# Normalised tokens of the third batch on: split into two 16-bit pieces and transposed by one DMA a batch instead of TensorE transposes

**Profile.** One profiled execution on the slowest core, in us unless ns is written; L12 is line 12 of the kernel. 1 busy time (PEld: TensorE's weight loads), 2 busy tenths in 40 slices (PEclk: granted clock), 3 DMA queues, 4 the chain that ended last, 5 costly groups with the idle time before them and its releaser, 6 DMA issues.

```text
span 729.7 us, 21738 instructions
## 1 busy us (share of the span) xinstructions
PE 696.7 (95%) x7404; PEld 589.1 (81%) x7404; DVE 612.0 (84%) x2252; ACT 592.3 (81%) x1938; POOL 472.6 (65%) x606
## 2 busy tenths in 40 slices
PE   4888999999999999999999999999999999999997
PEld 2677888878788888888888878888888887878886
DVE  7888479788979888888888897888888979888875
ACT  4544588888989898988898889888898988888962
POOL 5356457675766667676767676766676766666753
PEclk9999999999999999999999999999999999999999
DMA  5420429675866776797659676978577957787460
GB/s 176 133 86 16 146 49 227 132 172 113 203 132 157 158 174 132 139 180 180 146 117 218 116 171 143 178 157 175 117 178 121 207 113 166 133 174 145 88 117 15
DMA packets 247177, 103.97 MB, mean 142 GB/s; under 512 B 203780, under 2 KB 241156, under 8 KB 247068
## 3 DMA queue, kind: packets, MB, share of 16 engines
q1 hardware_dynamic: 247068, 102.60, 66.1%
HBM read 31.27 MB, written 20.97 MB: 72 GB/s over the span
## 4 chain that ended last, share of the span: by engine, by line
PE 65%; DVE 18%; issue 8%; ACT 4%; POOL 3%; DMA 1%; DVEq 0%; SPq 0%; POOLq 0%; ACTq 0%
PE gu L868 30%; PE acc L868 15%; PE so L868 5%; PE m L868 5%; PE so L1008 4%; PE r_ps L868 3%; DVE chain L760 3%; DVE probs L747 3%; DVE inter L773 2%; DVE i_hi L780 2%; DVE chain L754 2%; POOL p_pieces L378 2%; ACT probs L508 1%; DVE moved L608 1%; ACT w_hi L444 1%
## 5 line engine op out<-in xcount | busy, mean ns | idle before, releaser
L371 POOL TENSOR_TENSOR i_lo<-inter,i_hi 128x256 f16<-128x256 f32 x256 | 183.8, 718 | 237.9 <-DVE i_hi L780 194.8
L868 PE MATMUL gu<-xT_hi,w_hi 128*128 128x256 f16 x1024 | 280.5, 274 | 12.1 <-DVE inter L773 8.2
L508 ACT ACTIVATE probs<-probs,nmax 128x128 f32<-128x128 f32 (+1 forms) x512 | 230.0, 450 | 63.2 <-DVE nmax L747 60.1
L868 PE MATMUL gu<-xT_lo,w_hi 128*128 128x256 f16 x1024 | 280.0, 273 | 0.0
L868 PE MATMUL gu<-xT_hi,w_lo 128*128 128x256 f16 x1024 | 280.0, 273 | 0.0
L747 DVE CUSTOM_DVE_ANT_0 probs<-so,mask 128x128 f32<-128x128 f32 (+1 forms) x512 | 176.9, 351 | 74.4 <-PE so L868 64.5
L378 POOL TENSOR_TENSOR p_pieces<-probs,p_pieces 128x384 f16<-128x384 f32 x256 | 233.8, 915 | 5.4 <-ACT p_pieces L444 2.1
L444 ACT ACTIVATE p_pieces<-probs 128x384 f16<-128x384 f32 x256 | 131.4, 513 | 3.9 <-ACT probs L508 0.4
L868 PE MATMUL acc<-w_hi,i_hi 128*128 128x256 f16 x480 | 130.9, 273 | 1.3 <-POOL i_lo L371 0.9
L868 PE MATMUL acc<-w_lo,i_hi 128*128 128x256 f16 x480 | 130.8, 273 | 0.0
L868 PE MATMUL acc<-w_hi,i_lo 128*128 128x256 f16 x480 | 130.8, 273 | 0.0
(11 more groups left out here) (93 smaller groups left out, 949.9 us busy)
## 6 DMA issues: line engine op xcount, KB each, us to landing
q_rows<-q_pieces SPq DMA_DIRECT2D x16, 512.0 KB, 3.5
k_rows<-k_pieces SPq DMA_DIRECT2D x32, 256.0 KB, 3.4
q_stack<-q_rows SPq DMA_DIRECT2D x16, 512.0 KB, 4.4
k_stack<-k_rows SPq DMA_DIRECT2D x32, 256.0 KB, 4.1
x_in<-x SPq DMA_DIRECT2D x16, 256.0 KB, 3.4
x_res<-x SPq DMA_DIRECT2D x16, 256.0 KB, 4.3
out<-o_sb SPq DMA_DIRECT2D x15, 256.0 KB, 3.0
pk<-packed SPq DMA_DIRECT2D x8, 384.0 KB, 4.6
```

The source lines that it names most:

```text
L371: nc.gpsimd.tensor_tensor(i_lo[:, n % 4, :], inter[:, n % 3, :], i_hi[:, n % 4, :], ALU.subtract).then_inc(i_split, 1)
L508: op = nc.scalar.activation(probs[:, h % PROBS, c0:c1], probs[:, h % PROBS, c0:c1], ACT.Exp, bias=nmax[:, h % 4, t:t + 1], scale=-1.0, acc ...
L868: op = nc.tensor.matmul(out_, w, moving, start=begin and j == 0, stop=end and j == len(terms) - 1, skip_group_check=loose)
```

**Starting point.**

| | before |
|---|---|
| time, median of 3 runs | 731.25 us (729.74 to 731.37) |
| time of the profiled execution | 731.46 us |
| span of the profiled execution | 729.7 us |
| TensorE matmul (PE) busy | 696.7 us (95%) |
| TensorE weight load (PEld) busy | 589.1 us (81%) |
| VectorE (DVE) busy | 612.0 us (84%) |
| ScalarE (ACT) busy | 592.3 us (81%) |
| GpSimd (POOL) busy | 472.6 us (65%) |
| DMA queue of the program, share of 16 engines | 66.1% |
| chain of waits that ended last, by engine | PE 65%, DVE 18%, issue 8%, ACT 4%, POOL 3%, DMA 1% |

**Computes.**

```python
xn = _layernorm(x)                                  # x: 16 x 256 x 256
# attention
q = (xn @ Wq).reshape(B, S, H, hd); kv_latent = xn @ Wkv
k = (kv_latent @ Wk).reshape(B, S, H, hd); v = (kv_latent @ Wv).reshape(B, S, H, hd)
mask = (ki <= qi) & ((qi - ki < 128) | (ki < 16))
attn = softmax(where(mask, einsum('bqhd,bkhd->bhqk', q, k) * hd ** -0.5, min))
attention = einsum('bhqk,bkhd->bqhd', attn, v).reshape(B, S, D) @ Wo
# feed-forward; Wg, Wu, Wd are dequantised from 4-bit codes and scales
gate, up = xn @ Wg.T, xn @ Wu.T
inter = gelu_tanh(gate) * up
return x + attention + inter @ Wd.T
```

**Patch.** From the third batch on (b > 1) ScalarE and VectorE split the normalised tokens before they are transposed: they read `xn` in SBUF and write both pieces into `x_pieces`, with a permutation of the features in the addresses of what they write. In slot `TOKENS[b] + 2` SyncE then issues one DMA transpose (128 rows by 1024 16-bit columns) from `x_pieces` into `xT_both`, which holds both pieces. The four TensorE transposes of these 14 batches are gone. TensorE waits for the DMA (`xT_loaded`) where it first reads the tokens; the waits for the buffer of three batches earlier move from ScalarE to SyncE. `pT` shares its memory with `pk` and `sc`, which are used in the first slots alone.

```diff
--- before.py
+++ after.py
@@ -135,8 +135,10 @@
         zero = sb("zero", [P, 1])
         rstd = sb("rstd", [P, TT])
         xn = sb("xn", [P, TT, D])
-        xT_hi = sb("xT_hi", [P, 3, KT, S], F16)
-        xT_lo = sb("xT_lo", [P, 3, KT, S], F16)
+
+        x_pieces = sb("x_pieces", [P, 2, KT, TT, P], F16)
+        xT_both = sb("xT_both", [P, 3, 2, KT, S], F16)
+        xT_hi, xT_lo = xT_both[:, :, 0], xT_both[:, :, 1]
 
         A_WQ, A_WKV, A_WK, A_WV, A_WO, A_END = 0, 512, 768, 1024, 1280, 1792
         aw = sb("aw", [P, A_END])
@@ -157,7 +159,6 @@
         probs = sb("probs", [P, PROBS, 3 * P])
 
         p_pieces = sb("p_pieces", [P, PAIRS, 2, 2 * 3 * P], F16)
-        pT = sb("pT", [P, KEPT, 2 * 3, P], F16)
         rowsum = sb("rowsum", [P, 2, TT, H])
         rrow = sb("rrow", [P, TT, H])
 
@@ -172,8 +173,11 @@
         i_lo = sb("i_lo", [P, 4, S], F16)
         ffn = sb("ffn", [P, 3, TT * D])
         o_sb = sb("o_sb", [P, TT * D])
-        pk = sb("pk", [P, IN_FLIGHT, 3 * S], I32)
-        sc = sb("sc", [P, IN_FLIGHT, 3 * S])
+
+        shared = sb("shared", [P, 6 * 3 * S])
+        pk = shared[:, 0:9 * S].bitcast(I32).rearrange("p (c n) -> p c n", n=3 * S)
+        sc = shared[:, 9 * S:18 * S].rearrange("p (c n) -> p c n", n=3 * S)
+        pT = shared[:, 0:12 * S].bitcast(F16).rearrange("p (h c q) -> p h c q", h=KEPT, q=P)
 
         sc_rows, give = sc[0:SPREAD * P // 16, SPREAD - 1, :], spread[0:SPREAD * P // 16, 0:SPREAD * P]
         moved = sb("moved", [P, 2, 3 * S], I32)
@@ -207,6 +211,7 @@
         x_loaded, res_loaded = [sem("x_loaded0"), sem("x_loaded1")], sem("res_loaded")
         bn_done, aggr_done, stats_ready = sem("bn_done"), sem("aggr_done"), sem("stats_ready")
         rstd_done, xn_ready = sem("rstd_done"), sem("xn_ready")
+        xT_loaded = [sem("xT_loaded0"), sem("xT_loaded1")]
         x_transposed, x_hi_done, x_split = sem("x_transposed"), sem("x_hi_done"), sem("x_split")
         lat_done, lat_hi_done, lat_split = sem("lat_done"), sem("lat_hi_done"), sem("lat_split")
         q_done, q_hi_done, q_split = sem("q_done"), sem("q_hi_done"), sem("q_split")
@@ -291,6 +296,15 @@
                 sp.dma_start_transpose(pT[:, h % KEPT:h % KEPT + 2, :, :].rearrange("p h c q -> p (h c) q"),
                                        p_pieces[:, m % PAIRS].rearrange("p h n -> p (h n)")).then_inc(pT_loaded[m % PAIRS], 16)
 
+            def transpose_tokens(b):
+
+                sp.wait_ge(x_split, b + 1)
+                if b > 2:
+                    sp.wait_ge(gu_done, last_step(b - 3) + 1)
+                    sp.wait_ge(q_done, b - 2)
+                sp.dma_start_transpose(xT_both[:, b % 3].rearrange("p a t (c s) -> p (a t c) s", c=TT),
+                                       x_pieces[:, :, :, :, :].rearrange("p a t c d -> p (a t c d)")).then_inc(xT_loaded[b % 2], 16)
+
             def load_residual(b):
                 if b > 0:
                     sp.wait_ge(ffn_done, b)
@@ -307,6 +321,8 @@
                 if n in (4, 7, 11):
                     load_chunk({4: 5, 7: 6, 11: 7}[n])
                 for b in range(B):
+                    if b > 1 and n == TOKENS[b] + 2:
+                        transpose_tokens(b)
                     if b > 1 and n == TOKENS[b - 2] + 2:
                         load_tokens(b)
                     if n == {0: 24, 1: 35, 2: 40}.get(b, STEPS * b + 5):
@@ -358,7 +374,10 @@
 
                 pool.wait_ge(rstd_done, b + 1)
                 if b > 0:
-                    pool.wait_ge(x_transposed, b)
+                    if b < 3:
+                        pool.wait_ge(x_transposed, b)
+                    else:
+                        pool.wait_ge(x_split, b)
                 nc.gpsimd.tensor_scalar(xn[:, t, :], x_in[:, b % 2, t, :], nm[:, t:t + 1], rstd[:, t:t + 1],
                                         ALU.add, ALU.mult).then_inc(xn_ready, 1)
 
@@ -452,9 +471,12 @@
                 hi_piece(aw_hi[:, c0:c1], aw[:, c0:c1], UP, aw_hi_done)
 
             def tokens_hi(b):
-                if b > 2:
-                    act.wait_ge(gu_done, last_step(b - 3) + 1)
-                    act.wait_ge(q_done, b - 2)
+                if b > 1:
+                    if b > 2:
+                        act.wait_ge(xT_loaded[(b - 1) % 2], 16 * ((b - 1) // 2))
+                    act.wait_ge(xn_ready, TT * (b + 1))
+                    hi_piece(x_pieces[:, 0].rearrange("p t c d -> p c d t"), xn[:, :, :].rearrange("p c (d t) -> p c d t", t=KT), 1.0, x_hi_done)
+                    return
                 act.wait_ge(x_transposed, b + 1)
                 hi_piece(xT_hi[:, b % 3], m[:, :].rearrange("p (t s) -> p t s", t=KT), 1.0, x_hi_done)
 
@@ -663,6 +685,10 @@
 
             def tokens_lo(b):
                 dve.wait_ge(x_hi_done, b + 1)
+                if b > 1:
+                    lo_piece(x_pieces[:, 1].rearrange("p t c d -> p c d t"), xn[:, :, :].rearrange("p c (d t) -> p c d t", t=KT),
+                             x_pieces[:, 0].rearrange("p t c d -> p c d t"), 1.0, x_split)
+                    return
                 lo_piece(xT_lo[:, b % 3], m[:, :].rearrange("p (t s) -> p t s", t=KT), xT_hi[:, b % 3], 1.0, x_split)
 
             def latent_lo(b):
@@ -881,7 +907,7 @@
 
             def m_free(n):
 
-                for done, uses in ((x_split, used(TOKENS, n)), (lat_split, used(LATENT, n)), (q_split, used(LATENT, n - QUERIES)),
+                for done, uses in ((x_split, used(TOKENS[:2], n)), (lat_split, used(LATENT, n)), (q_split, used(LATENT, n - QUERIES)),
                                    (k_split, used(LATENT, n - KEYS)), (v_split, 2 * used(LATENT, n - VALUES))):
                     if uses > 0:
                         pe.wait_ge(done, uses)
@@ -903,7 +929,14 @@
                         op = nc.tensor.transpose(m[:, S * t + P * tt:S * t + P * tt + P], xn[:, tt, t:D:KT], ident[:, :])
                 op.then_inc(x_transposed, 1)
 
+            def tokens_ready(b):
+                if b < 2:
+                    pe.wait_ge(x_split, b + 1)
+                else:
+                    pe.wait_ge(xT_loaded[b % 2], 16 * (b // 2))
+
             def latent(b):
+                tokens_ready(b)
                 if b == 0:
                     pe.wait_ge(aw_ready, 1)
                 m_free(LATENT[b])
@@ -950,7 +983,7 @@
             def gate_up(n):
                 b, i = STEP[n]
                 if i == 0:
-                    pe.wait_ge(x_split, b + 1)
+                    tokens_ready(b)
                 if b < 2:
                     pe.wait_ge(w_ready, i // 2 + 1)
                 if n > 2:
@@ -1052,7 +1085,7 @@
                 if n < STEPS * B:
                     attention_of(n)
                 for b in range(B):
-                    if b > 0 and n == TOKENS[b]:
+                    if b == 1 and n == TOKENS[b]:
                         transpose_tokens(b)
                     if n == LATENT[b]:
                         latent(b)
```

**After the run.** The kernel now needs 5.8% more time.

The changed kernel takes 773.48 us (median of 4 runs, 771.63 to 776.3) against 731.31 us: the ratio is 1.0583, with a 95% interval of 1.0555 to 1.0611. It is 42 us slower; the forecast of 732 us missed by far.

A forecast was written before the change was run, and what follows sets the result against it. TensorE, busy for 95% of the span, was taken to bound the kernel nearly everywhere. From 731.3 us, 6 us of removed transposes came off and 7 us of DMA stalls were added: 732 us, range 725 to 739 us.

The forecast's parts named there:

- the splitting keeps its size: Splits on ScalarE and VectorE: same size as before, so the same cost to a tenth of a microsecond.
- the transposes hold TensorE for 7 us in 14 batches: Four TensorE transposes removed per batch: 14 x 0.5 = 7 us, of which some 6 us should come through.
- the last three batches have no room for the DMA: DMA between split and first reader: only two, three and two slots there, so TensorE stalls 6 to 8 us together.
- 2.4 had been expected: Batches 13 and 15: TensorE stands still 2.4 us in each, waiting for the DMA.
- 1.5 to 2.5: Batch 14: a stall of 1.5 to 2.5 us, with one slot more but a pair of heads queued ahead.
- the gain is given back in the last three batches: Whole kernel: 731.3 - 6 + 7 = 732 us, stalls in the last three batches cancelling the removed transposes.
- a slow landing of the DMA under load: Last three batches: a 6.5 us landing makes each stall 5 us, 740 us; slower by over 0.3% had 0.42.
- the 3.3 us assumed: DMA transpose of the tokens: estimated to land 3.3 us after issue.

**Why the prediction was wrong.**

**The main cause.** The changed kernel is 42 us slower, and 32.5 us of it come from the order in which the two splitting instructions go through the 16-bit pieces: each 2-byte element lies about 512 bytes from the one before. For 512 elements a partition they take 2486 ns on ScalarE and 2435 ns on VectorE, where the kernel before took 597 and 681 ns. With the order of the elements turned round (read from the 32-bit tokens with a hop of 8 bytes, written in a row) they took 660 and 682 ns, and the kernel 741.0 us in place of 773.5. With the order kept, and a layout in which the two elements of a pair are neighbours, they took 616 and 682 ns, and the kernel 741.95 us in its one run. So it is the hop in the pieces and not the order of reading the tokens. VectorE also reads the high piece with this hop; for it, writing and reading were not told apart.

The price is not the engines' own time alone. Both work for several streams in a fixed order, and the row maximum of the scores waits behind the split; TensorE's waits for VectorE (row maximum and gated product) were 15.5 us before, 36.3 us in the changed kernel and 15.7 us with the order turned round. The clock comes on top. Between the second batch's latent and the thirteenth, a stretch with nine splits, the changed kernel took 443.8 us and the one with ordered writes 418.4, which is 25.4 us less. Of these, 17.5 us are waits for VectorE (22.8 against 5.3). In the changed kernel the granted clock also fell to 0.50, the 1.2 GHz level, behind four of these waits, for some 3.4 us each; half of that is lost to the lower clock, about 7 us in all, an estimate. With ordered writes it stayed at 1.00 there.

The Trainium skill, "Vector Engine (DVE) Microarchitecture Reference", § 5.2 "Measured stream behaviour on trn2", on the access granule, says that a port keeps its full rate only while elements come in runs of at least two adjacent 4-byte words, and that a hop of 4 KiB on every element of the output slows VectorE, by its table for 32-bit words to 1.71 ns a column against 1.054. The traces agree in direction for 2-byte elements, but at a much higher price: 2435 ns / 512 = 4.8 ns an element on VectorE and 2486 / 512 = 4.9 on ScalarE, by these runs. In two cases they are faster than that rule has it, and the measurement decides. With two 2-byte elements side by side, only 4 bytes, both engines were within 4% of the kernel before (616 and 682 ns). A read that hopped by 8 bytes between 4-byte elements cost nothing that can be seen on VectorE (682 against 681 ns).

**Step by step.**

- That the splitting keeps its size and so costs the same to a tenth of a microsecond: this step failed, and it is by far the largest miss. The splits took 2.49 and 2.44 us in place of 0.60 and 0.68. The number of elements was looked at and the addresses were not. The diff had them in plain sight: the output's layout is piece, feature parity, token half, feature, but it is written with the parity innermost. It is not the only miss: with ordered writes the kernel would still have taken 741.0 us, not 732.
- That the transposes hold TensorE for 7 us in 14 batches, of which some 6 come through: right as far as it can be read by itself. In the stretch with nine batches' transposes, the two kernels with ordered writes were 3.9 and 4.3 us faster than the kernel before, in single traces from two sets of runs, in which the kernel before differs by 1 us over its whole length; for 14 batches that makes 5 to 7 us, an estimate. Over the whole kernel less was left: with ordered writes and the last three batches prepared early enough it took 726.9 us against 730.35, 3.5 us less (ratio 0.9947, interval 0.9926 to 0.9968). TensorE's waits for VectorE were 17.4 us in it against 15.5 before. Its span was 4.0 us shorter in the median than the kernel before's in the same set of runs (724.6 against 728.6 us), but the time outside the span was longer (2.0 to 2.9 against 1.8 us), and no run shows why.
- That the last three batches have no room for the DMA, so that TensorE stands still for 6 to 8 us in all: right in mechanism, too small. With ordered writes the three waits came to 10.4 us, and in the changed kernel to 12.3. The waits of batches 13 and 15 (of 0 to 15) were 3.31 and 2.56 us with ordered writes, where 2.4 had been expected. That of batch 14 was 4.54 in place of 1.5 to 2.5: its transpose was issued 4.3 us after its pieces were ready, behind the transpose of a pair of heads' probabilities, which had been counted, and an output store, which had not. The clock was left out altogether. Behind the waits of batches 14 and 15 TensorE's granted clock fell to 0.50; after the 4.54 us TensorE worked some 5.9 us at that level and lost about 3 us more by it, an estimate. Preparing these batches earlier made the kernel with ordered writes 14.1 us faster (741.0 to 726.9) and the changed kernel 11.7 us (773.5 to 761.7).
- That the gain is given back in the last three batches, which makes 732 us: the sum lacked its largest term. Taken one after the other from the changed kernel, ordered writes gave 32.5 us and the earlier preparation 14.1, and what was left lay 3.5 us below the kernel before. The order of the steps matters by some 2 us: with the earlier preparation first, it gave 11.7 and the ordered writes 34.9.

The rival cause that the prediction named, a slow landing of the DMA under load, was no main cause: in the changed kernel the transposes landed 3.2 us after issue in the median, 5.0 at most, and the three that TensorE waited for were read 3.1 to 4.0 us after issue. With ordered writes these were 3.4 to 4.4 us, so against the 3.3 us assumed it gave about 1 us, in batch 14.

**What to carry to other kernels.**

When a permutation moves into the addresses of an engine's instruction, price it by a row with the same addresses, not by one with the same number of elements. Where a choice is left, let the read of the 32-bit operand hop (by 8 bytes here) and write the 16-bit output in a row: here that made 2.4 us into 0.7. And when a DMA replaces an instruction just ahead of its reader, count what lies before it in its queue, and what TensorE's clock loses after the wait, besides the landing time.

**What the runs showed of the hardware that was not expected.**

- Single 2-byte elements that alternate between places 512 bytes apart took 4.8 ns an element on VectorE, which wrote and read them so, and 4.9 ns on ScalarE, which only wrote them (2435 and 2486 ns / 512). The same data written in a row, or as pairs of neighbours, took 1.2 to 1.3 ns, all costs of the instruction included (616 to 682 ns / 512).
- A wait of TensorE of 3.31 us left the granted clock at 1.00 in the kernel with ordered writes, while waits of 2.56 and of 4.54 us in the same kernel were followed by a fall to 0.50. In the changed kernel two waits of 1.78 us, ending at 258.32 and 497.33 us, were followed by a fall, and one of 1.78 us, ending at 417.11, was not. So in these traces the length of the last wait alone does not tell whether the clock falls.
